# A cross-attention, retention and tree-FFN kernel: its last two heads, its leaf sums and its tail in another order

### What does this kernel compute?

```python
x = x + xattn(layernorm(x), ctx)                 # q, k, v, softmax, w_o; B=4, Q=128, K=2048, 16 heads of 64
X = layernorm(x)
Q, K, V = xpos(X @ W_Q), xpos(X @ W_K, downscale), X @ W_V      # 8 heads of 16
Y = ((Q @ K.T) * decay) @ V
Yn = (Y - mean(Y)) * rsqrt(var(Y) + 1e-5) * gn_weight + gn_bias # by head
x = x + silu(X @ W_G) * Yn @ W_O
xn = layernorm(x);  xf = (xn - mean(xn)) / sqrt(std(xn) + 1e-5)
def fff(x, nw, nb, w1, b1, w2, b2, act):
    node = 0
    for _ in range(8):
        node = 2 * node + 1 + (x . nw[node] + nb[node] > 0)
    leaf = node - 255
    return act(x @ w1[leaf] + b1[leaf]) @ w2[leaf] + b2[leaf]
q, k, v = (fff(xf, ..., relu) for each of three trees)
y = xf + softmax(q @ k.T / sqrt(128)) @ v
out = xn_in + y + fff(y, ..., gelu)              # xn_in is x before this layer
```

### What does the change do?

- The transposes and context products of the last two heads get an order of their own (`DRAIN`, `drain`), in quarters of a pair instead of halves, with the second layers of batch 2 between them.
- Two of the four ScalarE splits of the next batch's context stand before the exponentials of their slot and no longer behind them.
- GpSimd folds products before VectorE sums them: for the first layer of batches 0 and 1 (trees 0 to 3) and of batch 2 (trees 0 and 1) 2 x 64 channels to 64, for the second layer of trees 0 and 1 of batches 0 to 2 16 blocks to 4 (before: to 8).
- The second layers of batch 3, and the last tree of batch 2, are summed on TensorE block by block with the bias; no sum on VectorE is left there. The last tree of batch 2 leaves GpSimd for VectorE, ScalarE and TensorE, and stands behind the last gathers' issue.
- VectorE takes the rotary products from PSUM and does the normalisations; for batch 3 it also masks half the queries. W_V is centred by head once, so that the retention's output has no mean to take away; ScalarE squares it. The two normalisations before the trees become one, with one statistic and three powers on GpSimd.
- In batch 3 the scores and the values of the retention get PSUM banks of their own; GpSimd's share of a first layer falls from 11 to 7 hidden units, ScalarE's of a second from 12 to 10.
- The exponential and Gelu tables of the tail are loaded by dummy operations ahead of their use.

```diff
 def shares(b, t):
     if b == B - 1:
-        return (11, 12, 0) if t < 3 else (8, 8, 4)
-    return LW, LW // 2, 0
+        return (7, 10, 0) if t < 3 else (8, 8, 4)
+    return (0, 12, 4) if (b, t) == (B - 2, 3) else (LW, LW // 2, 0)
...
+DRAIN = [
+    [("T", HEADS - 2, 0), ("T", HEADS - 2, 1), ("T", HEADS - 1, 0), ("T", HEADS - 1, 1), ("T", HEADS - 2, 2),
+     ("T", HEADS - 2, 3), ("X", HEADS + 1, 0), ("T", HEADS - 1, 2), ("T", HEADS - 1, 3)],
+    [("X", HEADS + 3, 0)],
+]
 def ring_items(slot):
-    out = [("T", slot - 2, g) for g in range(CH)] if 0 <= slot - 2 < HEADS else []
+    if slot >= HEADS:
+        return DRAIN[slot - HEADS] if slot - HEADS < len(DRAIN) else []
+    out = [("T", slot - 2, g) for g in range(CH)] if slot >= 2 else []
...
-                for l in range(n):
-                    pe.wait_ge(S["block_ready"], 12 * t + l + 1)
-                    add(rows[:, D * l:D * (l + 1)], t < 3 and l == 0)
-                pe.wait_ge(S["part_ready"], t + 1)
-                add(tree[:, t, :], False, True).then_inc(S["sum_done"], 1)
+                def by_act(first, end):
+                    for l in range(first, end):
+                        pe.wait_ge(S["block_ready"], 10 * t + l + 1)
+                        last = add(rows[:, D * l:D * (l + 1)], False, t < 3 and l == n - 1)
+                    return last
+                if pieces in (None, 0):
+                    if t == 3:
+                        pe.wait_ge(S["res_ready"], B)
+                        add(res[:], True)
+                    pe.wait_ge(S[f"got_down{t}"], 16 * B)
+                    add(rows[:, W1:DOWN_ROW], t < 3)
+                    by_act(0, n // 2)
+                if pieces in (None, 1):
+                    if t == 3:
+                        by_act(n // 2, n)
+                    pe.wait_ge(S["down_ready"], 2 * (B - 1) + t + 1)
+                    for l in range(n, LW - shares(B - 1, t)[2]):
+                        add(rows[:, D * l:D * (l + 1)])
+                    if t == 3:
+                        pe.wait_ge(S["own_ready"], 2)
+                        for l in range(LW - shares(B - 1, t)[2], LW):
+                            last = add(rows[:, D * l:D * (l + 1)], False, l == LW - 1)
+                    else:
+                        last = by_act(n // 2, n)
+                    last.then_inc(S["sum_done"], 1)
...
                 elif k in ("score0", "score1"):
-                    first = 4 * (k == "score1")
-                    if not first:
+                    second = int(k == "score1")
+                    if b == B - 1 and not second:
+                        pe.wait_ge(S["qmask_last"], 1)
+                    else:
                         pe.wait_ge(S["qmask_ready"], b + 1)
+                    if b < B - 1 and second:
+                        pe.wait_ge(S["sm_ready"], 2 * b + 1)
+                    elif b < B - 1:
                         pe.wait_ge(S["v_ready"], b + 1)
                         pe.wait_ge(S["eg_ready"], b + 1)
-                    else:
-                        pe.wait_ge(S["sm_ready"], 2 * b + 1)
-                    mm(m, qk_x[:, 1, :], qmask[:, first:first + 4, :]).then_inc(S["sc_done"], 1)
+                    mm(score_at(b, second), qk_x[:, 1, :], qmask[:, 4 * second:4 * second + 4, :])\
+                        .then_inc(S["sc_done"], 1)
...
+            def drain():
+                before, last = PAIRS - 2, PAIRS - 1
+                transposes(HEADS - 2, 0)
+                transposes(HEADS - 2, 1)
+                pe.wait_ge(S["ring_free"], BY_DVE[("T", HEADS - 3, 3)])
+                context_quarter(before, 2)
+                transposes(HEADS - 1, 0)
+                context_quarter(before, 3).then_inc(S["av_done"], 1)
+                transposes(HEADS - 1, 1)
+                transposes(HEADS - 2, 2)
+                pe.wait_ge(S["av_taken"], PAIRS - 1)
+                pe.wait_ge(S["ring_free"], BY_DVE[("T", HEADS - 1, 0)])
+                context_quarter(last, 0)
+                transposes(HEADS - 2, 3)
+                outputs(before, ring_slot(("X", HEADS + 1, 0))).then_inc(S["ring_filled"], 1)
+                pe.wait_ge(S["ring_free"], BY_DVE[("T", HEADS - 1, 1)])
+                context_quarter(last, 1).then_inc(S["av_done"], 1)
+                transposes(HEADS - 1, 2)
+                transposes(HEADS - 1, 3)
+                pe.wait_ge(S["ring_free"], BY_DVE[("T", HEADS - 1, 2)])
+                context_quarter(last, 2)
+                pe.wait_ge(S["ring_free"], BY_DVE[("T", HEADS - 1, 3)])
+                context_quarter(last, 3).then_inc(S["av_done"], 1)
...
-                elif k == "qk":
-                    act.wait_ge(S["qk_done"], b + 1)
-                    nc.scalar.copy(qk_ab[:].rearrange("p a b -> p (a b)"), m).then_inc(S["qk_copied"], 1)
...
+                elif k == "square":
+                    act.wait_ge(S["y_done"], b + 1)
+                    nc.scalar.square(ysq, y_at(b)).then_inc(S["ysq_ready"], 1)
...
+                if s == HEADS:
+                    for item in RING_ORDER[RING[("T", HEADS - 2, 0)]:]:
+                        if item == ("T", HEADS - 1, 1):
+                            take_context(PAIRS - 2)
+                        if item[0] == "T":
+                            upper_pt(item[1], item[2])
+                        if item == ("T", HEADS - 2, 0):
+                            down_part(B - 2, 1, 0, 2)
+                        if item == ("T", HEADS - 2, 1):
+                            down_part(B - 2, 1, 2, 4)
+                        if item == ("T", HEADS - 1, 0):
+                            down_part(B - 2, 1, 4, 8)
...
+                if s % H == 0 and 0 < s // H < B:
+                    upper_ct(CH * (s // H) + 2)
+                    upper_ct(CH * (s // H) + 3)
...
+            def first_product(t):
+                n = shares(B - 1, t)[0]
+                w = up_rows_at(B - 1, t)[:, D * n:W1].rearrange("p (l d) -> p l d", d=D)
+                src = (xf_ps if t < 3 else y_ps).rearrange("p (o d) -> p o d", o=1).to_broadcast([P, LW - n, D])
+                dve.wait_ge(S[f"got_up{t}"], 16 * B)
+                dve.wait_ge(S["xf_copied"], 1 + t // 3)
+                link(tt(w, w, src, ALU.mult))
+            def own_blocks(b):
+                rows, own = down_rows_at(b, 3), shares(b, 3)[2]
+                dve.wait_ge(S["got_down3"], 16 * (b + 1))
+                dve.wait_ge(*h_done(b, 3))
+                w = rows[:, D * (LW - own):W1].rearrange("p (l d) -> p l d", d=D)
+                h = hid[:, 3, LW - own:LW].rearrange("p (l o) -> p l o", o=1).to_broadcast([P, own, D])
+                tt(w, w, h, ALU.mult).then_inc(S["own_ready"], 1)
             def hidden_layer(b, t):
                 rows = up_rows_at(b, t)
                 w = rows[:, 0:W1].rearrange("p (l d) -> p l d", l=LW)
                 n = shares(b, t)[0]
+                if (b, t) == (B - 2, 3):
+                    src = y[:].rearrange("p (o d) -> p o d", o=1).to_broadcast([P, LW, D])
+                    dve.wait_ge(S["got_up3"], 16 * (b + 1))
+                    link(tt(w, w, src, ALU.mult))
+                    link(nc.vector.reduce_sum(hid[:, 3, :], w, axis=AXX))
+                    tt(hid[:, 3, :], hid[:, 3, :], rows[:, W1:UP_ROW], ALU.add).then_inc(S["hid_ready"], 1)
+                    return
                 if b < B - 1:
                     dve.wait_ge(S["up_ready"], 4 * b + t + 1)
+                    w = w[:, :, 0:D // 2] if halved(b, t) else w
...
+                elif k == "rope":
+                    dve.wait_ge(S["qk_done"], b + 1)
+                    roped = tt(qk_ab[:].rearrange("p a b -> p (a b)"), m, xp[:].rearrange("p a b -> p (a b)"), ALU.mult)
+                    roped.then_inc(S["roped"], 1)
+                    if b == B - 1:
+                        dve.wait_ge(S["roped"], b + 1)
+                        tt(qk_x[:], qk_a, qk_b, ALU.add).then_inc(S["qkx_ready"], 1)
+                        dve.wait_ge(S["qkx_ready"], b + 1)
+                        masked_queries(nc.vector, 0).then_inc(S["qmask_last"], 1)
...
+                    dve.wait_ge(S["ysq_ready"], b + 1)
+                    link(nc.vector.reduce_sum(gsq[:], groups(ysq), axis=AXX))
+                    nc.vector.tensor_scalar_add(var[:], gsq[:], EPS * RE).then_inc(S["var_ready"], 1)
+                    dve.wait_ge(S["gain_ready"], b + 1)
+                    tt(yc, y_at(b), gain[:], ALU.mult).then_inc(S["scaled"], 1)
...
+                    link(nc.vector.tensor_scalar_add(var[:, 1:2], mv[:, 0, 1:2], EPS))
+                    nc.vector.scalar_tensor_tensor(var[:, 2:3], mv[:, 0, 1:2], D / (D - 1.0), var[:, 1:2], ALU.mult,
+                                                   ALU.mult).then_inc(S["var_ready"], 1)
...
+            def centre_values():
+                dve.wait_ge(S["ld_rest"], 16 * 8)
+                w = wsm[:, 4, :]
+                link(nc.vector.reduce_sum(gsq[:], groups(w), axis=AXX))
```

(180 more changed lines are left out.)

296 lines of the change are left out of this document (142 added, 154 removed).

### Where does the old version spend its time?

The page is one execution under the profiler, slowest core; times in us unless marked ns, Lnnn a source line. Parts: engine busy times, 40 slices in busy tenths (PEclk is TensorE's granted clock), DMA queues, the critical chain, the costliest instruction groups (busy, mean ns, idle before and its releaser), DMA issues.

```text
span 703.7 us, 10609 instructions
## 1 busy us (share of the span) xinstructions
PE 600.5 (85%) x4046; PEld 527.4 (75%) x4046; DVE 474.9 (67%) x809; ACT 392.1 (56%) x830; POOL 277.9 (39%) x273
## 2 busy tenths in 40 slices
PE   3799999999999999888999999798999998763172
PEld 2578888989998888677878998687878897742162
DVE  2566656666677777686687777785778778732544
ACT  2465555676654655866545756665546656511361
POOL 3110002021221217762241539751332559637873
PEclk9999999999999999999999999999999999965586
DMA  9610000021000016210110063400300072003813
GB/s 201 198 34 1 1 1 1 1 61 31 31 1 1 1 37 273 78 46 1 51 75 0 2 207 165 123 2 1 124 1 1 6 263 90 20 1 123 330 46 127
DMA packets 21353, 48.52 MB, mean 69 GB/s; under 512 B 1460, under 2 KB 14648, under 8 KB 17208
## 3 DMA queue, kind: packets, MB, share of 16 engines
q0 software_dynamic: 4608, 34.74, 13.4%
q1 hardware_dynamic: 16008, 12.79, 6.8%
q10 hardware_dynamic: 688, 0.33, 0.2%
HBM read 47.59 MB, written 0.26 MB: 68 GB/s over the span
## 4 chain that ended last, share of the span: by engine, by line
PE 57%; DVE 20%; ACT 11%; POOL 5%; issue 3%; DMA 2%; ACTq 0%; POOLq 0%; DVEq 0%
PE ps_s L351 21%; PE ps_av L351 17%; PE ps_ring L523 12%; DVE chunk_max L991 7%; ACT prob L756 5%; PE ps_m L351 4%; DVE hid L853 3%; PE ps_ring L351 3%; DVE pt_lo L824 3%; ACT pt_hi L784 2%; DVE tree L884 1%; ACT leaf L697 1%; DVE silu L824 1%; DMA ident<-ident_in_dram 1%; POOL leaf L1100 1%
## 5 line engine op out<-in xcount | busy, mean ns | idle before, releaser
L784 ACT CAST pt_hi<-ps_ring 128x512 fp32r<-128x512 f32 x256 | 144.4, 590 | 143.2 <-PE ps_ring L523 142.7
L824 DVE TENSOR_TENSOR pt_lo<-ps_ring,pt_hi 128x512 fp32r<-128x512 f32 x256 | 170.0, 686 | 64.6 <-ACT pt_hi L784 64.4
L756 ACT ACTIVATE prob<-ps_s,neg_max 128x1024 f32<-128x1024 f32 x128 | 141.6, 1114 | 51.2 <-DVE neg_max L1034 51.0
L523 PE MATMUL ps_ring<-ident,prob 128*128 128x128 f32 x1024 | 145.6, 274 | 20.4 <-DVE q_lo L824 13.2
L523 PEld LDWEIGHTS ps_ring<-ident,prob 128*128 128x128 f32 x1024 | 116.9, 141 | 49.5 <-issue 28.9
L991 DVE TENSOR_REDUCE chunk_max<-ps_s 128x1 f32<-128x1024 f32 x128 | 150.6, 1216 | 3.8 <-PE ps_s L351 3.7
L351 PE MATMUL ps_av<-pt_hi,c_hi 128*128 128x256 f32 x512 | 151.0, 295 | 0.0
L351 PE MATMUL ps_av<-pt_lo,c_hi 128*128 128x256 f32 x512 | 144.7, 283 | 0.0
L351 PE MATMUL ps_av<-pt_hi,c_lo 128*128 128x256 f32 x512 | 144.7, 283 | 0.0
L351 PE MATMUL ps_s<-ct_hi,q_hi 128*128 128x512 f32 x256 | 113.0, 441 | 8.9 <-ACT prob L756 6.4
L351 PE MATMUL ps_s<-ct_hi,q_lo 128*128 128x512 f32 x256 | 102.1, 399 | 0.0
(11 more groups left out here) (247 smaller groups left out, 738.6 us busy)
## 6 DMA issues: line engine op xcount, KB each, us to landing
stage<-ctx_t_dram SPq DMA_DIRECT2D x16, 256.0 KB, 3.7
stage<-ctx_rows_dram SPq DMA_DIRECT2D x16, 256.0 KB, 2.9
leaf<-w_v_dram SPq DMA_DIRECT2D x1, 512.0 KB, 12.4
leaf<-w_o_dram SPq DMA_DIRECT2D x1, 512.0 KB, 14.7
dec<-decay_dram SPq DMA_DIRECT2D x1, 512.0 KB
nw<-node_w_dram SPq DMA_DIRECT2D x1, 510.0 KB
wsm<-w_small_dram SPq DMA_DIRECT2D x1, 448.0 KB
leaf<-wq_t_dram SPq DMA_DIRECT2D x1, 384.0 KB, 8.8
```

The costliest lines, as they stand in the source:

```text
L523: last = nc.tensor.transpose(o[:, i * P:(i + 1) * P], prob[:, n % 2, k:k + P], ident[:])
L756: nc.scalar.activation(prob[:, n % 2, 1024 * e:1024 * (e + 1)], ps_s[:, 1024 * e:1024 * (e + 1)], ACT.Exp, bias=neg_max[:, n:n + 1], accum ...
L784: nc.scalar.copy(pt_hi[:, pp, row:row + KPC, P * (n % 2):P * (n % 2 + 1)], ps_ring[:, i % 2, :].rearrange("p (k q) -> p k q", k=KPC))\
L824: return nc.vector.tensor_tensor(o, a, b_, op)
```

### What were the times without the change?

| what | value |
| --- | --- |
| time, median of 3 (lowest to highest) | 706.95 us (706.34 to 710.87) |
| the profiled execution: time, span | 705.86 us, 703.7 us |
| busy PE / DVE / ACT / POOL | 600.5 / 474.9 / 392.1 / 277.9 us |
| the chain that ended last, by engine | PE 57%, DVE 20%, ACT 11%, POOL 5% |
| row maximum of the first and of the last head, start | 21.1 us, 595.5 us |

### What was predicted before the run?

TensorE paced the head loop, VectorE's sums bound batch boundaries, and a serial chain of small operations bound the tail. Gains of 12 and 14 us made 26, so 681 us; with some lost, 685 us, between 674 and 697.

### Faster or slower?

Run time went down by 3.2%.

The changed kernel takes 685.23 us (684.36 to 686.36, 4 runs) against 708.91 us (706.34 to 710.99) beside it: ratio 0.9676, 95% interval 0.9647 to 0.9705. The profiled executions took 705.86 us before and 685.50 us after, with spans of 703.7 and 683.3 us.

What follows compares the result with a forecast made beforehand.

Steps and rivals of the forecast that it cites:

- 14 us in the tail: Behind the last head: sum of shorter query, score, normalisation, drain and leaf-layer steps, less 1 us for the last sum.
- 4 us lost: Whole kernel: some gain lost because GpSimd's folds lie beside VectorE's work, so 685 us instead of 681 us.
- Shorter sums on VectorE: Head loop, where batches meet: hidden and leaf sums read less, rotary products and normalisations return to VectorE; 12 us counted.
- 11, 4 and 3 us: Head loop: ten hidden sums 11 us, four leaf sums 4 us, VectorE's rotary products and normalisations about 3 us.
- Query stage: Tail, query copy to masked queries: 4.7 us over ScalarE and GpSimd becomes 1.9 us on VectorE with half a mask.
- scores 1.3 us less: Tail: retention scores in PSUM banks of their own take 1.3 us less.
- Mean-free norm: Tail, normalisation beginning at 633.20 us: mean folded into the weights and gain waiting ready save about 2 us.
- one normalisation: Tail, from x2 to xf: one statistic and no second pass shorten 5.8 us to 3.4 us.
- Drain: Tail: the new order of the drain gives about 3 us.
- Last leaf layers: Tail: smaller GpSimd shares in the last leaf layers give about 3 us.
- The longer last sum: Tail: the last sum, longer on TensorE, costs 1 us.
- Strongest way to the other side: Head boundaries: folds lengthen GpSimd's chain by 32 us, 22 us hold VectorE's sums back; tail gives 14 us; 715 us.

### Why was the prediction right in the time and half wrong in the reasons?

The forecast was 685 us (674 to 697) as a sum of 12 us in the head loop, 14 us in the tail and 4 us lost; 685.23 us was measured. In the profiled executions the head loop (from the row maximum of head 15 to that of head 63) gave 13.2 us and the tail behind it 7.0 us. The main cause of the gain is that VectorE's small steps no longer stand ahead of a head's row maxima while they wait for another engine. With only silu's sum and product put back on VectorE the heads took 10.7 us longer and the kernel 698.43 us: there a sum of 128x128 elements that takes 0.21 us alone stood for 3.98 us, and ended 0.07 us after the GpSimd product of 4.58 us beside it. With only the last tree's steps put back by half a slot the heads took 6.1 us longer and the kernel 690.84 us. With these two, the folds and the place of ScalarE's context splits all undone, 11.4 of the head loop's 13.2 us were gone and the kernel took 699.02 us; the context splits' place undone alone cost 1.0 us.

- *Shorter sums on VectorE, with rotary products and normalisations back there, give 12 us in the head loop.* The size came out by luck, the reason is wrong; and the terms named, 11, 4 and 3 us, add up to 18, of which no reason says why 12 were counted. The sums did become 1.06 and 0.9 us shorter, but without the folds that shorten them the kernel took 683.69 us, no longer than with them. The step that failed: a sum on the chain was priced by its own length, and what the fold adds to GpSimd ahead of it was counted as a loss of a few us at most. It was an even trade: between 100 and 600 us VectorE waited 11.2 us for GpSimd behind the folds where it had waited for nothing. The 3 us for rotary products and normalisations were not tried alone; all that the rest of the change gave, with the four parts undone, is 1.8 us.
- *What the prediction passed over.* Silu did not appear in it, though the profile before had the sign: its product of 128x128 elements took 3.56 us on VectorE in batches 1 and 2, and 0.29 us in batches 0 and 3. It ended 0.14 us after a GpSimd product of 4.56 us that ran beside it. The move of the last tree's comparison by half a slot was not priced either; before the change VectorE stood 2 us in front of it, ahead of a head's maxima, with nothing to do. Nor was the third tree's hidden sum, which stood right ahead of the maxima of heads 32 and 48 and moved behind them: their spacing fell from 12.2 to 7.5 us, and the three heads behind each took most of it back (net 0.5 and 2.0 us, with the other edits in it; no run took it apart).
- *Query stage 3 us and scores 1.3 us less.* Nothing of it came in the profiled execution: from the retention's normalised input (ready at 618.23 us before, 603.00 after) to the retention's output it took 15.0 us before and 15.2 us after. VectorE's masked queries were ready at 608.4 us, but TensorE's program has a product of batch 2 in front of the scores, and that waited for GpSimd's folds of batch 2's third tree, done at 609.24 (they are no new ones); then TensorE, at a granted clock of 0.50 from 604 to 622 us (1.2 GHz, the lower of its two levels) against 0.62 from 618 to 638 us before, needed 3.54 us for the values' product against 2.03 us. In other kernels that keep this stretch the clock rose sooner: 1.97 us for that product with the last tree's steps moved back, and 1.4 to 2.3 us less up to the retention's residual in five of six further profiles. In these five, input to output took 1.2 to 2.1 us less than before: part of the 4.3 us was there, and the clock decided whether it showed.
- *Mean-free norm 2 us, one normalisation 2.4 us.* Right: 2.0 us from the retention's output to the residual, 2.5 us from there to the trees' input (5.8 to 3.4 us).
- *Drain 3 us.* 1.3 us: the last head's output is added 20.1 us behind its maximum before, 18.7 us after.
- *Last leaf layers 3 us.* 4.2 us from the last trees' choice to the attention's output. TensorE was granted 1.00 (2.4 GHz) from 645 to 660 us, where it had just summed the last tree of batch 2, and 0.70 in the sums from 665 to 674 us before; of the value tree's sum 22 matmul records take 2.47 us on the chain, where 26 took 4.34 us. So part of this gain is the clock's and not the smaller GpSimd shares'; no run took it apart. The first layer of the value tree now waits for its gather, 10.41 us on the chain.
- *The longer last sum costs 1 us.* Mis-sized: 6.75 us for 16 blocks against 4.05 us for 9 (32 and 18 matmul records), 2.7 us more in the profiled execution. With VectorE's sum put back the stretch from the Gelu to the last copy was 5.00 us, 1.1 to 2.5 us shorter than with TensorE's.
- *Strongest way to the other side, 715 us by folds that hold VectorE up.* The mechanism is there, at half the size: VectorE waited 11.2 us where 22 were feared. What it cost is about 1 us, since the sums got shorter by nearly what VectorE then waited.

The two errors, silu and steps left out and folds counted in, cancelled in the head loop, which is luck; the tail came out 7 us short, of which the 4 us set aside for losses took a part, and the profiled pair gained 20.4 us where the medians differ by 23.7 us.

### What carries over to other kernels?

A small VectorE operation that takes ten times its length in a profile is a wait in the guise of busy time: look at what GpSimd runs beside it, and move the operation to another engine (silu's sum took 0.31 us on ScalarE beside GpSimd's work), or behind the work that others wait for. Before moving half of a sum to a slower engine, ask whether that engine's part ends before the sum would have begun. In a program that engines run in order, half a slot decides whether a wait stands ahead of the critical step or behind it; undo parts one by one, since a sum of effects can be right for the wrong parts.

### What did the hardware show that was not expected?

- VectorE's reciprocal took 0.95 us, as alone, beside the same GpSimd work that held a sum of one tile and a constant for 3.98 us and a product of two tiles for 1.46 to 3.56 us.
- TensorE's clock moves short stretches by microseconds from run to run. Two readings of the stretch in which the retention's values' product took 3.54 and 1.97 us, of the changed kernel and of the one with steps moved back (the stretch, its length, busy time and records, granted clock, DMA share, GB/s):

```profile
604.00:622.00 18.00, 12.54 (x43) 0.50 0.00 1
```

```profile
612.00:630.00 18.00, 11.05 (x45) 0.59 0.02 4
```

- The start differs likewise: the maximum of head 15 came between 148.0 and 150.7 us in the eight profiles; seven of them are changed kernels, and none of the edits undone touches this code. The first twelve score products took 4.35 us on the chain of the changed kernel and 5.47 us with silu moved back, the next twelve 3.04 and 4.62 us, at granted clocks of 0.96 and 0.92 from 9 to 30 us: that is the whole 2.7 us. Differences of 2 us between whole kernels say little here; stretches between marks say more.
